# Attention stage: the bounce ahead of the store, a scaling of its own for the new key, and the late attends behind the whole query projection

## The edit

Sync queue: in the first group the bounce of the late probabilities stands ahead of the store of xs (in later groups the load of xs stays ahead of the bounce). GpSimd: the key's mean square, reciprocal root and scaling are done by themselves (`normed_key`), ahead of the query's rotation; the low part of the values comes after the rotation, and the queries' scale last. TensorE: the whole query projection stands ahead of the late attends, and the key is turned right behind the queries. ScalarE: the squares of the queries stand ahead of the copy of the attended output. One semaphore counts the masked scores of all four heads in place of four.

```diff
@@ sync
-                    if g == 0:
-                        store_xs(b, xs_of[b % 2])
-                    else:
-                        load_xs(b, b % 2, n)
-                    bounce_late(n - 1)
+                    if g > 0:
+                        load_xs(b, b % 2, n)
+                    bounce_late(n - 1)
+                    if g == 0:
+                        store_xs(b, xs_of[b % 2])
@@ gpsimd
+            def normed_key(n):
...
+                gp.wait_ge(s_vnh, n + 1)
+                gp.tensor_scalar(meansq[:, QH:], sumsq[:, QH:], 1.0 / D, EPS, ALU.mult, ALU.add).then_inc(s_kms, 1)
+                gp.wait_ge(s_kms, n + 1)
...
+                gp.tensor_tensor(rstd[:, QH:], meansq[:, QH:], neg_half[:, QH:], ALU.pow).then_inc(s_kpow, 1)
...
+                gp.wait_ge(s_kpow, n + 1)
...
+                gp.wait_ge(s_ks, n + 1)
+                gp.tensor_scalar(k_rot[:], k_sum[:], rstd[:, QH:], 1.0, ALU.mult, ALU.mult).then_inc(s_kr, 1)
+
+            def rotate(n):
+                gp.wait_ge(s_qab, n + 1)
+                gp.tensor_tensor(q_rot[:], q_a[:], q_b[:], ALU.add).then_inc(s_qr, 1)
+
+            def query_scale(n):
+                form_wait(gp)
                 gp.wait_ge(s_sum, n + 1)
-                gp.tensor_scalar(meansq[:], sumsq[:], 1.0 / D, EPS, ALU.mult, ALU.add).then_inc(s_ms, 1)
+                gp.tensor_scalar(meansq[:, 0:QH], sumsq[:, 0:QH], 1.0 / D, EPS, ALU.mult, ALU.add).then_inc(s_ms, 1)
                 gp.wait_ge(s_ms, n + 1)
...
-                gp.tensor_tensor(rstd[:], meansq[:], neg_half[:], ALU.pow).then_inc(s_pow, 1)
+                gp.tensor_tensor(rstd[:, 0:QH], meansq[:, 0:QH], neg_half[:, 0:QH], ALU.pow).then_inc(s_pow, 1)
                 form_wait(gp)
                 gp.wait_ge(s_pow, n + 1)
                 gp.tensor_scalar(neg_scale[:], rstd[:, 0:QH], -SCALE, 1.0, ALU.mult, ALU.mult).then_inc(s_rs, 1)
-                form_wait(gp)
-                if not is_step(n, 0):
-                    gp.wait_ge(s_knt, n)
-                gp.wait_ge(s_ks, n + 1)
-                gp.tensor_scalar(k_rot[:], k_sum[:], rstd[:, QH:QH + 1], 1.0, ALU.mult, ALU.mult).then_inc(s_kr, 1)
...
                 keys(n)
+                normed_key(n)
+                rotate(n)
                 values(n, 1 - u)
-                rotate(n)
+                query_scale(n)
@@ scalar
                     project(n, 1 - u)
                     keys(n)
+                    square_queries(n)
                     attended(n)
                     values(n, 1 - u)
...
-                    square_queries(n)
@@ tensor
                     next_kv((2, 3))
-                    project_q(next_w, (0, 1), next_xs)
+                    project_q(next_w, range(C), next_xs)
 
                 if not is_step(n, 1):
                     pe.wait_ge(s_ll, n - 1)
                     for c in LATE_CHUNKS:
                         ins = mm3(ps[:, 6, :], both(v[1 - u], c), late_cols(c), False, c == LATE_CHUNKS[-1])
                     ins.then_inc(s_pv, 1)
-                if not last:
-                    project_q(next_w, (2, 3), next_xs)
-
...
                 if not last:
                     turn_queries(n)
+                    turn_key(n)
                 pe.wait_ge(s_vl, n)
                 pe.wait_ge(s_vnl, n)
                 attend(0)
                 if last:
                     turn(KC - 1)
                 attend(1)
-                if not last:
-                    turn_key(n)
```

More of the change, by code:

```diff
@@ L235, in cond_resid_kernel @@
         s_qk = [sem(f"scores{h}") for h in range(QH)]
-        s_s = [sem(f"scores_masked{h}") for h in range(QH)]
+        s_s = sem("scores_masked")
         s_e = sem("exp")
@@ L245, in cond_resid_kernel @@
         s_vnh = sem("v_new_hi")
+        s_kms, s_kpow = sem("k_mean_square"), sem("k_rstd_ready")
         s_pv, s_oth, s_otl = sem("attended"), sem("oT_hi_ready"), sem("oT_lo_ready")
@@ L443, in load_mask @@
                 if n is not None:
-                    sp.wait_ge(s_s[QH - 1], n - 1)
+                    sp.wait_ge(s_s, (n - 1) * QH)
                 sp.dma_start(row_mask[u][:], mask_rows[one(b)].to_broadcast([P, KEYS])).then_inc(s_rmd[u], 16)
@@ L612, in values @@
                                  ALU.subtract).then_inc(s_vl, 1)
-            def rotate(n):
-                gp.wait_ge(s_qab, n + 1)
-                gp.tensor_tensor(q_rot[:], q_a[:], q_b[:], ALU.add).then_inc(s_qr, 1)
+            def normed_key(n):
                 if not isinstance(n, int):
@@ L620, in rotate @@
                 form_wait(gp)
+                gp.wait_ge(s_vnh, n + 1)
+                gp.tensor_scalar(meansq[:, QH:], sumsq[:, QH:], 1.0 / D, EPS, ALU.mult, ALU.add).then_inc(s_kms, 1)
+                gp.wait_ge(s_kms, n + 1)
+                if not is_step(n, 0):
+                    gp.wait_ge(s_kr, n)
+                gp.tensor_tensor(rstd[:, QH:], meansq[:, QH:], neg_half[:, QH:], ALU.pow).then_inc(s_kpow, 1)
+                form_wait(gp)
+                gp.wait_ge(s_kpow, n + 1)
+                if not is_step(n, 0):
+                    gp.wait_ge(s_knt, n)
+                gp.wait_ge(s_ks, n + 1)
[4 more added lines that the diff above has]
+            def query_scale(n):
+                form_wait(gp)
                 gp.wait_ge(s_sum, n + 1)
-                gp.tensor_scalar(meansq[:], sumsq[:], 1.0 / D, EPS, ALU.mult, ALU.add).then_inc(s_ms, 1)
+                gp.tensor_scalar(meansq[:, 0:QH], sumsq[:, 0:QH], 1.0 / D, EPS, ALU.mult, ALU.add).then_inc(s_ms, 1)
                 gp.wait_ge(s_ms, n + 1)
                 if not is_step(n, 0):
-                    gp.wait_ge(s_kr, n)
-                gp.tensor_tensor(rstd[:], meansq[:], neg_half[:], ALU.pow).then_inc(s_pow, 1)
+                    gp.wait_ge(s_rs, n)
+                gp.tensor_tensor(rstd[:, 0:QH], meansq[:, 0:QH], neg_half[:, 0:QH], ALU.pow).then_inc(s_pow, 1)
                 form_wait(gp)
@@ L650, in _ @@
             xs_lo(0, 0, xs0)
+            normed_key(0)
             gp.wait_ge(s_mst, 16)
@@ L653, in _ @@
             keys(0)
+            query_scale(0)
             values(0, 0)
@@ L835, in project @@
                     act.wait_ge(s_sq, n)
-                    act.wait_ge(s_ms, n)
+                    act.wait_ge(s_kms, n)
                 act.activation(junk[:, QH, :], ps[:, 5, 0:D], ACT.Square, accum_out=sumsq[:, QH:QH + 1])
@@ L890, in step @@
                 for h in range(QH):
-                    act.wait_ge(s_s[h], n)
+                    act.wait_ge(s_s, n * QH - (QH - 1 - h))
                     act.activation(prob[:, h, :], prob[:, h, :], ACT.Exp, bias=neg_max[:, h:h + 1], scale=-1.0,
@@ L1220, in masked @@
                         scale=neg_scale[:, h:h + 1], scalar=3e38, op0=ALU.add, op1=ALU.min,
-                        accum_out=neg_max[:, h:h + 1]).then_inc(s_s[h], 1)
+                        accum_out=neg_max[:, h:h + 1]).then_inc(s_s, 1)
                 def inverse(h):
@@ L1540, in step @@
                     if h >= 2:
-                        pe.wait_ge(s_s[h - 2], n)
+                        pe.wait_ge(s_s, n * QH - (QH + 1 - h))
                     for k in range(2):
```

## The computation

```python
q = _rmsnorm(einsum(x, Wq), q_norm_w); k = _rmsnorm(einsum(x, Wk), k_norm_w); v = einsum(x, Wv)
q = _rope(q, pos); k = _rope(k, pos)
k_all = concatenate([k_cache[block_table], k]); v_all = concatenate([v_cache[block_table], v])
scores = einsum('bqhd,bkhd->bhqk', q, k_all) * SCALE
scores = where(valid, scores, -1e30)
probs = softmax(scores)
o = einsum('bhqk,bkhd->bqhd', probs, v_all)
return einsum('bse,de->bsd', o, Wo)
```

## The kernel as it stood

| what | value |
|---|---|
| median of 3 runs | 1425.78 us (1424.45 to 1426.9) |
| profiled execution, its own time | 1426.47 us |
| span of the profiled execution | 1424.8 us |
| TensorE matmul busy | 1354.7 us (95%) |
| TensorE weight load busy | 1136.1 us (80%) |
| VectorE busy | 1004.0 us (70%) |
| ScalarE busy | 777.0 us (55%) |
| GpSimd busy | 870.4 us (61%) |
| mean granted TensorE clock | 0.979 |

### Profiler output for the unedited kernel

How to read it: one execution, slowest core, us unless ns; L and a number is a source line. 1 busy time by engine, 2 the same in 40 slices (tenths; PEclk the granted TensorE clock), 3 DMA queues, 4 the chain that set the end, 5 groups by cost and what they waited for, 6 DMA issues and landing times.

```text
span 1424.8 us, 23476 instructions
## 1 busy us (share of the span) xinstructions
PE 1354.7 (95%) x7240; PEld 1136.1 (80%) x7240; DVE 1004.0 (70%) x2232; ACT 777.0 (55%) x1561; POOL 870.4 (61%) x969
## 2 busy tenths in 40 slices
PE   8999999877677999999999999999999999999998
PEld 6888877766566888888888888888888888888876
DVE  4544423855456788788888887887888888878876
ACT  4644211443345666666665666666666656665564
POOL 0333245364455776776777687767677776877653
PEclk9999999998879999999999999999999999999999
DMA  8566675042424555565555555555655555545444
GB/s 185 210 220 220 212 268 176 25 143 74 127 76 130 174 153 156 152 186 142 153 174 158 159 147 175 153 157 155 177 147 152 174 160 160 147 129 145 143 163 177
DMA packets 266214, 225.60 MB, mean 158 GB/s; under 512 B 149254, under 2 KB 226183, under 8 KB 262919
## 3 DMA queue, kind: packets, MB, share of 16 engines
q1 hardware_dynamic: 262024, 190.91, 46.4%
q0 software_dynamic: 4096, 33.56, 6.7%
HBM read 185.07 MB, written 72.89 MB: 181 GB/s over the span
## 4 chain that ended last, share of the span: by engine, by line
PE 71%; DVE 10%; issue 6%; POOL 5%; ACT 3%; DMA 2%; SPq 1%; DVEq 0%; POOLq 0%; ACTq 0%
PE ps L1291 21%; PE ps L1293 20%; PE ps L1292 20%; PE ps L1567 4%; POOL rstd L626 2%; DVE prob_turned L1175 2%; PE ps L1477 1%; ACT prob L892 1%; PE ps L1483 1%; DMA prob_rows<-prob_turned 1%; POOL pT_lo L642 1%; PE ps L1313 1%; DMA pT_lo<-prob_rows 1%; POOL q_rot L616 1%; DVE oT_lo L945 1%
## 5 line engine op out<-in xcount | busy, mean ns | idle before, releaser
L892 ACT ACTIVATE prob<-prob,neg_max 128x640 f32<-128x640 f32 x256 | 211.8, 828 | 85.6 <-DVE neg_max L1217 85.5
L1217 DVE CUSTOM_DVE_ANT_0 prob<-ps,row_mask,neg_scale 128x640 f32<-128x640 f32 x256 | 222.6, 882 | 37.5 <-PE ps L1293 33.3
L642 POOL TENSOR_TENSOR pT_lo<-pT_lo,pT_hi 128x1024 fp32r<-128x1024 f32 x63 | 151.8, 2410 | 156.9 <-ACT pT_hi L692 156.9
L673 POOL TENSOR_SCALAR prob<-prob,row_inv 128x640 f32<-128x640 f32 x256 | 201.6, 802 | 53.1 <-DVE row_inv L1225 50.1
L1291 PE MATMUL ps<-pT_hi,v_hi 128*128 128x512 f32 x320 | 140.8, 440 | 42.9 <-POOL pT_lo L642 42.9
L1291 PE MATMUL ps<-kT_hi,qT_hi 128*128 128x320 f32 x512 | 163.6, 320 | 4.1 <-POOL kT_lo L638 1.0
L1293 PE MATMUL ps<-kT_hi,qT_lo 128*128 128x320 f32 x512 | 158.2, 309 | 0.0
L1292 PE MATMUL ps<-kT_lo,qT_hi 128*128 128x320 f32 x512 | 158.2, 309 | 0.0
L591 POOL DMA_DIRECT2D kv_rows<-in_kv x128 | 62.5, 489 | 153.5 <-issue 108.7
L1293 PE MATMUL ps<-pT_hi,v_lo 128*128 128x512 f32 x320 | 129.7, 405 | 0.0
L1292 PE MATMUL ps<-pT_lo,v_hi 128*128 128x512 f32 x320 | 128.8, 403 | 0.0
(11 more groups left out here) (246 smaller groups left out, 3842.9 us busy)
## 6 DMA issues: line engine op xcount, KB each, us to landing
kv_rows<-in_kv POOLq DMA_DIRECT2D x128, 256.0 KB, 4.4
prob_rows<-prob_turned SPq DMA_DIRECT2D x63, 512.0 KB, 2.6
pT_lo<-prob_rows SPq DMA_DIRECT2D x252, 128.0 KB, 2.8
k_in<-kv_rows SPq DMA_DIRECT2D x256, 64.0 KB, 3.0
v_in<-kv_rows SPq DMA_DIRECT2D x64, 256.0 KB, 3.4
wq_in<-in_wq SPq DMA_DIRECT2D x32, 384.0 KB, 4.2
row_mask<-mask_rows SPq DMA_DIRECT2D x64, 160.0 KB, 3.7
w_in<-in_w SPq DMA_DIRECT2D x9, 1024.0 KB, 6.0
```

The source lines that it names most:

```text
L642: gp.tensor_tensor(late(pTl), f32(late(pTl)), f32(late(pTh)), ALU.subtract).then_inc(s_ll, 1)
L673: gp.tensor_scalar(prob[:, h, :], prob[:, h, :], row_inv[:, h:h + 1], 1.0, ALU.mult, ALU.mult).then_inc(s_pn, 1)
L892: act.activation(prob[:, h, :], prob[:, h, :], ACT.Exp, bias=neg_max[:, h:h + 1], scale=-1.0, accum_out=row_sum[:, h:h + 1]).then_inc(s_e, 1)
L1217: dve.tensor_tensor_reduce(out=prob[:, h, :].rearrange("p (k n) -> p k n", k=2), in0=ps[:, bank:bank + 2, 0:KHALF], in1=row_mask[u][:].rea ...
```

## On the chip

Change in run time: -4.6%.

| what | before | after |
|---|---|---|
| median | 1425.37 us (4 runs) | 1359.9 us (4 runs, 1359.09 to 1360.5) |
| ratio to before, 95% interval | | 0.9539 (0.9523 to 0.9556) |
| span of the profiled execution | 1424.8 us | 1357.4 us |
| TensorE matmul busy | 1354.7 us (95%) | 1327.8 us (98%) |
| GpSimd busy | 870.4 us (61%) | 909.8 us (67%) |

What follows compares the result with a forecast made beforehand. The prediction took TensorE to bound the attention stage in the steady state, 16.35 us a step. From 1425.8 us it subtracted 38 us for the first group and 8 us for the other steps: 1380 us, range 1368 to 1396.

Steps and rivals of the forecast that it cites:

- The main cause: Sync queue, first group: probabilities turned by 422.1 us, bounce starting at 432.5 behind the store of xs; first, some 10 us earlier.
- The step that failed: First group of eight steps, 338.5 to 510.4 us: 41 us lost against 16.35 us a step, 38 counted as gained.
- The share of the low clock: First group: of 41 us lost, TensorE waits 36.1 us for late probabilities; the rest is the lower granted clock around those waits.
- The key's own scaling: Other 55 steps: takes away TensorE's wait for k_rot, 0.43 us a step; its copies leave the start of the scores.
- The later late attends: Other 55 steps: oT_lo comes at 910.3 us or a little later, so the output projection waits about 0.25 us.
- the two steady terms: Other 55 steps: key scaling's gain against the later late attend's wait, net 0.15 us a step, 8 us.
- The way feared for the other side: All 62 steps: oT_lo and query rotation and turn 0.6 us later, GpSimd delaying scores' scale; 0.8 us a step, about 1430 us.

## Afterwards

### Why the forecast had the direction right and the first group too small

**The main cause, which the forecast named, is measured: the bounce stood behind the store of xs in the sync queue.** The bounce is the way of the late probabilities through DRAM. In the first group that store waits for the parts of x made at the end of the step, and all behind it in the queue waited with it. Moving the bounce ahead of it, and nothing else, took the kernel from 1426.54 to 1370.29 us, 56.3 us, where the whole change gained 65.5 us. The Trainium skill, in "DMA: Bandwidth & Descriptors", section "Anatomy of one DMA — SWDGE (gpsimd) path", says that DMA engines do not wait on semaphores and that any such wait happens on the issuing sequencer before dispatch; the trace agrees: the store of the probabilities went out at 432.54 us, although they were turned at 422.1 us, and goes out 0.03 us behind the turn once it stands first.

**The step that failed is the size of this term: 38 us forecast, 56.3 us measured.** It was read from a stretch that began at 338.5 us and was counted as eight steps of 21.5 us. That is a mean of two kinds, four slow steps of 25.3 to 26.1 us and four of 16.1 to 17.9 us, and the slow stretch begins earlier: two more slow bounces lie before 338.5 us. The source has the count too: the store of xs stood ahead of the bounce in six steps. Between the two kernels the late subtractions lie 10.4 us apart at the first bounce, 20.0 us at the second, and 56.8 us at the sixth. Six bounces at about 9.5 us are the 56 us. The size could be read before: the page of the kernel before lists 42.9 us of TensorE's idle time for pT_lo, the low part of the late probabilities, in the trace they are six waits, and the 36.1 us of the chosen stretch were five, one of which (8.5 us, ended at 340.87 us) belongs to the second bounce, whose loss lies before the stretch. Had the six been multiplied by the loss of a slow step, 25.9 - 16.35 = 9.5 us, the sum would have been 1425.4 - 57 - 8 = 1360 us.

**The share of the low clock was too small for the same reason, and its cause was right.** The forecast took what the waits did not explain, 41 - 36.1 = 5 us, for the lower granted clock around them. In the six slow steps of the kernel before, TensorE idles 6.75 to 8.5 us for the late probabilities; behind that the granted clock is 0.50 (1.2 GHz) and the matmuls stand 0.42 us apart in place of 0.23 us. The stretch from the first late attend to the output projection grows by 13.2 us over the six steps, on the chain that sets the step; 42.9 us of waits and 13.2 us are 56.1 us, which is what moving the bounce gave (56.3). The Trainium skill, in "TensorE: Matmul & The Clock Gate", section "HAM oscillation — how this bites in real kernels", puts the penalty of a low clock at half of the low-clock time; by that rule 4 to 6 us of low clock in each slow step, some 27 us in all, cost some 13 us, by estimate. The trace agrees, with 13.2 us.

**That time does not come back by itself.** With TensorE kept at 2.4 GHz by idle transposes in those waits the kernel gained only 5.7 us, 1 us a slow step. A second way around takes over there, 24.9 us a step against 25.9 us: the store of xs waits for the end of the step, the bounce for the store, ScalarE's copy for the bounce, the exponentials for that copy, the probabilities' scaling for them, and the end of the step for those. Both ways go through the late bounce, so only moving the bounce frees both.

**The key's own scaling: right in size, in part by luck.** 0.43 us a step were forecast, the idle time of TensorE's weight loads for the scaled key. Adding the key's own scaling (and the small parts that come with it) to the moved bounce took 30.1 us off (1370.29 to 1340.2 us), and the steady step fell from 16.34 to 15.85 us, 0.49 us. But the weight load waited while a matmul ran: 0.47 us are listed ahead of the key's weight load at 914.91 us, and the matmul ahead of it ran until 914.87 us. At the turn of the key TensorE's matmuls gained only 0.26 us in the step that was read (2.66 to 2.40 us from the queries' turn to the last attend). The other half, 0.28 us (0.66 to 0.38 us), lies at the start of the scores, which the forecast named and gave no price.

**The later late attends: right in sign, near in size.** About 0.25 us a step were forecast, since oT_lo, the low part of the attended output, would come just behind the twelve turns. The times given there, 910.3 against 910.28 us, make 0.02 us; the rest is that the output projection starts 0.24 us before the turns end as listed (910.04 us), which the forecast did not say. With the late attends put back between the halves of the query projection the kernel took 1340.2 in place of 1359.9 us and the steady step 15.85 in place of 16.15 us: 0.30 us a step, 19.7 us in all. TensorE waits 16.3 us for oT_lo in 48 steps of the changed kernel, 0.34 us each, and in three steps only with the attends put back. This part of the change loses time. Without the key's scaling it loses more, 30.3 us, because the key then waits for the rotation that oT_lo delays.

The three measured steps on the way from the kernel before to the changed one are 56.3, 30.1 and -19.7 us. They share their ends, so their sum of 66.7 us says nothing of its own; it differs from the 65.5 us of the result because the kernels ran on different occasions. The net of the two steady terms is 30.1 - 19.7 = 10.4 us. The forecast put it at 8 us, with 0.15 us a step, where its own 0.43 and 0.25 us leave 0.18 us and 10 us.

The way feared for the other side, 0.8 us more in every step, did not come, though by a thin margin: in the steady step that was read the rotated query is ready at 849.84 us and the weight load of its turn starts at 849.91 us. In the later groups of the changed kernel TensorE's waits are those for oT_lo alone, so GpSimd's 39 us of added busy time did not hold it up there.

### What to carry to other kernels

- In a queue that issues in program order, a transfer that the next step needs must not stand behind one that waits for the end of this step. Here that order alone cost 4% of the kernel while it held in only six of 64 steps.
- Size such a term by the number of events times the loss of one, from the first event on; a mean over a window that begins in the middle of the slow stretch and ends in the usual one has neither the count nor the size right.
- Before a stall's side effect is treated by itself, look for the second-longest way around: here it was 1 us shorter, and caps what the treatment can give.
- When a change has several parts, the sum hides a loser: the best of the kernels here is the one without the third part, 1340.2 us against 1359.9 us. Before a matmul group is moved later, ask whether the copy and the subtraction of its result still fit before its reader.

### What the runs showed of the hardware that was not expected

- Idle transposes of TensorE into an unused bank during a wait of about 7 us kept the granted clock at 1.00, where it was 0.50 behind the same wait without them.
- A wait listed for TensorE's weight loads is not lost time of its matmuls: in the steady step that was read 0.47 us were listed ahead of the key's weight load, a matmul ran nearly all that time, and with that wait gone TensorE was 0.26 us faster there.
- GpSimd's power operation on a few columns has a large fixed part. The tile rstd, 500 to 1200 us, before and after:

```profile
L626 POOL TENSOR_TENSOR rstd<-meansq,neg_half x43: 1180/1180/1182, 504.5 to 1190.6; 128x5 f32<-128x5 f32 x43
```

```profile
L625 POOL TENSOR_TENSOR rstd<-meansq,neg_half x43: 558/559/561, 506.8 to 1186.3; 128x1 f32<-128x1 f32 x43
...
L644 POOL TENSOR_TENSOR rstd<-meansq,neg_half x43: 1027/1028/1028, 512.0 to 1191.5; 128x4 f32<-128x4 f32 x43
```

One column takes 0.56 us, four take 1.03 us and five 1.18 us, about 0.16 us a column on top of 0.4 us, by estimate from the three widths. Splitting five columns into one and four costs 0.41 us of GpSimd's time a step, and yet the kernel gains, because the key's part comes earlier and no longer holds up the key's turn and copies.
